# Loads in two groups, joined feed-forward turns, latent strips awaited quad by quad, and a causal mask moved to TensorE

## Chip, cores and metric

The kernel runs on one core of one Trainium2 chip. The metric is device time of one execution in microseconds (us), the median of three runs. TensorE is PE, its weight loads PEld; VectorE is DVE, ScalarE ACT, GpSimd POOL, and SyncE, which issues DMAs, SP.

## What is computed

Six residual blocks on x of 8 sequences × 512 tokens × 128 channels, all in float32:

```
x = x + 0.5 * ffn0(layernorm(x))     # gate, two relu^2 experts and one gated expert, routed per token
x = x + attention(layernorm(x))      # 16 heads of 64, causal
x = x + 0.5 * ffn0(layernorm(x))
x = x + 0.5 * peer(layernorm(x))     # product keys, top 16 of 4096 experts, 8 heads
x = x + latent(layernorm(x))         # 16 heads of 8, causal, over a latent of 64
x = x + 0.5 * peer(layernorm(x))
```

In `latent`, `attn = where(causal, q_lat · c_kv / sqrt(8), -inf)`, then a softmax over the keys and a weighted sum of `c_kv`.

## The kernel before

`build` runs `load_and_prepare`, then a stage for each block: `ffn_a`, `att`, `ffn_b`, `peer_a`, `lat`, `peer_b`. x stays in SBUF (`x_all`) throughout. A stage is one or more program blocks. In a block each engine has its own instruction list, semaphores order them, and every engine waits at the block's end for all the others. `stage.clear` is a small block that resets semaphores.

**Loads.** `load_and_prepare` has one list of loads. SP issues every second one (L2000), ACT the rest (L2044). PE and ACT then wait for all of them and form the latent weights in six small matmuls (L2014 to L2024) with ACT copies (L2031, L2035). The first feed-forward stage starts after that block.

**Feed-forward.** `ffn0_stage` works by turns: while the experts of one sequence run on PE (L394, L396, L401, L417, L420), the front of the next (norms, gate, attention-like mix, routing) runs beside them, over 12 steps. Two sequences are held at a time. `sequences(turns)` makes one block with a `stage.clear` behind it, and is called three times: once with the front of sequence 0 alone, once inside a hardware loop of three rounds with two turns each, and once with the last two turns:

```python
sequences([(None, (0, 0))])
with nc.Fori(0, SEQS // LANES - 1) as pair:
    sequences([((0, pair * 2), (1, pair * 2 + 1)), ((1, pair * 2 + 1), (0, pair * 2 + 2))])
sequences([((0, SEQS - 2), (1, SEQS - 1)), ((1, SEQS - 1), None)])
```

Between `att` and `ffn_b` a block loads two tables for `peer_a` (L2064, L2065) and waits for both.

**Latent.** `latent_stage` is one block. A quad is 4 heads of one sequence (`QUADS` = 4 per sequence, 32 in all), a step one tile of 128 queries of a quad (i = 0 to 3; 128 steps). In step n PE makes the scores of 4 heads (L1149), each a matmul over one group of 32 rows of the array, so that the four run side by side; (i+1)·128 keys are scored. DVE adds the causal mask and takes the negative maximum, one instruction for each head (L1072). In the step of i = 0 the maxima of the quad before are turned on PE (`shift`, L1192) and added to the queries (L1082). Five steps later PE makes the scores again, turned, with the shift in them (L1162, heads 0 to 2 and then head 3), adds the mask with one more matmul for each head (identity by mask, 128 columns, bf16, L1168), ACT takes the exponential (L1239), and at i = 2 PE mixes the values (L1202). Bank 7 is shared by `xn`, `query`, `key`, `values`, `shift`, `mix` and `back` (`side_uses`). The scores of step n wait for the maxima of step n−1, head by head.

The heads lie in strips that SP copies from `all_key_t` and `all_query_t`: 32 DMAs for each sequence, and the first step of a sequence waits for all 32 (`STRIP_LOADS`). SP begins only when POOL has filled the strip tiles (`filled` ≥ 11). POOL's list at the start: six memsets, then the `rstd` of the first sequence, on which DVE's normalise (L129) waits, then four memsets of one partition each.

Of the kernel before, what the change touches and what calls it, by code (L numbers as in the profile page):

```python
# [144 lines left out]
def ffn0_stage(nc, name, x_all, banks, w):  # L145
# [6 lines left out]
    with ExitStack() as ctx:  # L152
# [76 lines left out]
        def sequences(turns):  # L229
# [3 lines left out]
            def tokens(of, t):  # L233
                return x_all[:, bass.ds(of * TILES + t, 1), :].rearrange("p o c -> p (o c)")
# [277 lines left out]
        sequences([(None, (0, 0))])  # L512
        with nc.Fori(0, SEQS // LANES - 1) as pair:
            sequences([((0, pair * 2), (1, pair * 2 + 1)), ((1, pair * 2 + 1), (0, pair * 2 + 2))])
        sequences([((0, SEQS - 2), (1, SEQS - 1)), ((1, SEQS - 1), None)])
# [437 lines left out]
def latent_stage(nc, name, x_all, psum, w):  # L953

    with ExitStack() as ctx:
# [39 lines left out]
        strips_ready = stage.sem("strips_ready")  # L995
# [35 lines left out]
        STRIP_LOADS = 2 * 4 * QUADS * 16  # L1031

        with nc.Block() as block:

            @block.sync
            def _(sp):
                sp.wait_ge(filled, 11)
                for seq in range(SEQS):
                    sp.wait_ge(side_kept, side_at["key", seq] + 1)
                    if seq >= 2:  # L1040
                        sp.wait_ge(again_ready, 4 * STEPS * (seq - 1))
                    for k in range(QUADS):
                        for g in range(4):
# [3 lines left out]
                                         all_key_t[of, :]).then_inc(strips_ready, 16)  # L1047
                            sp.dma_start(query_strip(seq, k)[rows, :],
                                         all_query_t[of, :]).then_inc(strips_ready, 16)
                sp.wait_ge(strips_ready, STRIP_LOADS * SEQS)  # L1050

            @block.vector
            def _(dve):
# [11 lines left out]
                def largest(n):  # L1065
# [3 lines left out]
                    for g in range(4):  # L1069
                        dve.wait_ge(scores_ready, 4 * n + g + 1)  # L1070
                        made = banks[g][:, 0:(i + 1) * P]
                        nc.vector.tensor_tensor_reduce(made, made, w["causal_wide"][:, SEQ - (i + 1) * P:SEQ],  # L1072
                                                       -1.0, -MASKED, ALU.add, ALU.min,
                                                       shift[:, quad % 2, i, g * ROWS:g * ROWS + 1])\
                            .then_inc(max_ready, 1)
# [27 lines left out]
                dve.wait_ge(filled, 11)  # L1103
# [16 lines left out]
            def _(pool):  # L1120
                nc.gpsimd.memset(shift, 0.0).then_inc(filled, 1)
                for home in strip_homes:
                    nc.gpsimd.memset(home, 0.0).then_inc(filled, 1)
                nc.gpsimd.memset(key_strips[:], 0.0).then_inc(filled, 1)
                norm.gpsimd(nc, pool, 1)
                pool.wait_ge(norm.rstd_ready, 1)
                for g in range(4):
                    pool.wait_ge(filled, 6 + g)
                    nc.gpsimd.memset(key_strips[g * ROWS:g * ROWS + 1, :, :, :], 1.0).then_inc(filled, 1)
                pool.wait_ge(filled, 10)  # L1130
                nc.gpsimd.memset(values[:], 0.0).then_inc(filled, 1)
                pool.wait_ge(filled, 11)
                nc.gpsimd.memset(values[:, :, :, LAT_HEAD::SLOT], 1.0).then_inc(filled, 1)
# [6 lines left out]
            def _(pe):  # L1140
                def scores(n):
                    i, k, seq = n % TILES, n // TILES % QUADS, n // STEPS
                    if n % STEPS == 0:
                        pe.wait_ge(strips_ready, STRIP_LOADS * (seq + 1))
                    for g in range(4):
                        if n:
                            pe.wait_ge(max_ready, 4 * (n - 1) + g + 1)
# [4 lines left out]
                                         stop=True).then_inc(scores_ready, 1)  # L1152
# [19 lines left out]
                def side(what, at):  # L1172
# [16 lines left out]
                    if what == "shift":  # L1189
                        pe.wait_ge(max_ready, 4 * TILES * (at + 1))  # L1190
# [3 lines left out]
                    if what == "mix":  # L1194
                        seq, k = divmod(at, QUADS)
                        pe.wait_ge(exp_ready, 4 * TILES * (at + 1))
                        if at == 0:
                            pe.wait_ge(filled, 12)
# [32 lines left out]
            def _(act):  # L1231
# [12 lines left out]
                def keep(what, at):  # L1244
# [6 lines left out]
                    if what == "query":  # L1251
                        if at >= 1:
                            act.wait_ge(strips_ready, STRIP_LOADS * at)
# [900 lines left out]
```

## Time and profile before

| | |
|---|---|
| three runs | 5205.26, 5216.25, 5217.12 us; median 5216.25 |
| profiled execution | 5211.65 us, span 5209.6 us |
| busy shares of the span | PE 85%, PEld 32%, DVE 69%, ACT 67%, POOL 46% |
| mean granted TensorE clock | 0.938 of full speed |
| first instruction of `ffn_a`, `att`, `ffn_b` on DVE | 29.1, 278.0, 1215.1 us |
| first instruction of `peer_a`, `lat` on DVE | 1467.3, 2999.4 us |

A busy share is a mean over stages with different limits; each part of the change is read in its own stage. The granted clock is given as a share of 2.4 GHz; 0.50 is the lower of TensorE's two levels, 1.2 GHz. "Idle before" in a row is the time that the engine stood still before that instruction, with what ended it; "PEq L91" or "L2060" there is a block's end.

### The profile page before, as it was taken

The page shows a single profiled execution, that of the slowest core. Times are in us where ns is not written, and L with a number is a line of the kernel's source. Part 1 is how long each engine was busy: PE and PEld are TensorE (multiplying, and loading weights), DVE is VectorE, ACT ScalarE, POOL GpSimd, SP SyncE. Part 2 cuts the span into 40 slices and gives each one's busy share as a digit, 9 for nine tenths or more (in the row PEclk, how much of TensorE's full clock was granted, in tenths as well). Part 3 has the DMA queues.
Part 4 walks back from the last instruction along what each step waited for, and adds up shares of the span by engine and source line. Part 5 has one row for each costly group of instructions (what it writes and reads, how often), then busy time and mean ns, then how long its engine had stood idle before and what let it go on. Part 6 is the DMA issues. An engine that isn't in the chain of part 4 may idle for free. (4 is left out here: it accounts for less than half of the span.)

```text
span 5209.6 us, 76808 instructions
## 1 busy us (share of the span) xinstructions
PE 4407.5 (85%) x24684; PEld 1643.1 (32%) x24952; DVE 3570.4 (69%) x13030; ACT 3475.9 (67%) x5306; POOL 2416.2 (46%) x1627
## 2 busy tenths in 40 slices
PE   6889998897858888888888869999588888888887
PEld 3534444444522222222222134444222222222221
DVE  4656666665667777777777834544577777777787
ACT  2246666663319888888888713333288888888887
POOL 1144445541117558557756420000185576568564
PEclk9989999998969999999999968888699999999999
DMA  1000000000000000000000000000000000000000
GB/s 51 0 5 1 1 1 1 1 1 9 0 1 1 1 1 1 1 1 1 1 1 1 1 9 8 7 9 5 1 1 1 1 1 1 1 1 1 1 1 17
DMA packets 21102, 19.17 MB, mean 4 GB/s; under 512 B 8496, under 2 KB 16752, under 8 KB 20720
## 3 DMA queue, kind: packets, MB, share of 16 engines
q1 hardware_dynamic: 17360, 12.24, 1.0%
q8 instruction: 195, 3.19, 0.3%
q10 hardware_dynamic: 3360, 2.20, 0.1%
q14 instruction: 187, 1.53, 0.1%
HBM read 8.14 MB, written 2.10 MB: 2 GB/s over the span
## 5 line engine op out<-in xcount | busy, mean ns | idle before, releaser
L1852 ACT ACTIVATE peer_a_weight<-psum 128x1024 f32<-128x1024 f32 x1024 | 994.5, 1033 | 203.1 <-PE psum L1713 199.3
L1852 ACT ACTIVATE peer_b_weight<-psum 128x1024 f32<-128x1024 f32 x1024 | 994.6, 1034 | 202.8 <-PE psum L1713 199.0
L1617 DVE SCALAR_TENSOR_TENSOR peer_a_weight<-psum,peer_a_weight 128x1024 f32<-128x1024 f32 x595 | 714.0, 1219 | 298.1 <-ACT peer_a_weight L1852 295.8
L1617 DVE SCALAR_TENSOR_TENSOR peer_b_weight<-psum,peer_b_weight 128x1024 f32<-128x1024 f32 x595 | 713.9, 1219 | 297.9 <-ACT peer_b_weight L1852 295.7
L1713 PE MATMUL psum<-peer_b_split_t,table 128*128 128x512 bf16 x1915 | 555.6, 383 | 80.9 <-DVE peer_b_weight L1617 45.4
L1713 PE MATMUL psum<-peer_a_split_t,table 128*128 128x512 bf16 x1915 | 557.7, 385 | 77.6 <-DVE peer_a_weight L1617 42.3
L1736 PE MATMUL psum<-peer_a_weight,w_expert 128*32 128x512 f32 x4096 | 549.7, 609 | 11.7 <-ACT peer_a_mixed L1863 11.7
L1736 PE MATMUL psum<-peer_b_weight,w_expert 128*32 128x512 f32 x4096 | 548.5, 608 | 11.7 <-ACT peer_b_mixed L1863 11.7
L1676 POOL TENSOR_SCALAR peer_b_mask<-peer_b_weight 128x1024 bf16<-128x1024 f32 x170 | 473.6, 2786 | 180.4 <-ACT peer_b_weight L1852 171.4
L1676 POOL TENSOR_SCALAR peer_a_mask<-peer_a_weight 128x1024 bf16<-128x1024 f32 x170 | 473.0, 2782 | 181.1 <-ACT peer_a_weight L1852 172.1
L682 DVE CUSTOM_DVE_ANT_0 psum<-psum,w_causal_wide 128x128 f32<-128x128 f32 (+3 forms) x512 | 252.8, 494 | 308.9 <-PE psum L844 308.2
L1072 DVE CUSTOM_DVE_ANT_0 psum<-psum,w_causal_wide 128x384 f32<-128x384 f32 (+3 forms) x512 | 236.1, 524 | 320.8 <-PE psum L1149 320.5
L1239 ACT ACTIVATE lat_probs_t<-psum 128x256 f32<-128x256 f32 (+3 forms) x512 | 196.1, 437 | 374.8 <-PE psum L1168 374.8
L914 ACT ACTIVATE att_probs<-psum,att_neg_max 128x128 f32<-128x128 f32 (+3 forms) x512 | 271.6, 531 | 238.8 <-DVE att_neg_max L682 233.1
L1679 POOL TENSOR_TENSOR peer_a_weight<-peer_a_weight,peer_a_mask 128x1024 f32<-128x1024 f32 x170 | 363.5, 2138 | 14.2
L1679 POOL TENSOR_TENSOR peer_b_weight<-peer_b_weight,peer_b_mask 128x1024 f32<-128x1024 f32 x170 | 363.5, 2138 | 14.2
L1713 PEld LDWEIGHTS psum<-peer_a_split_t,table 128*128 128x128 bf16 x2048 | 156.0, 98 | 599.7 <-DVE peer_a_weight L1617 223.7
L1713 PEld LDWEIGHTS psum<-peer_b_split_t,table 128*128 128x128 bf16 x2048 | 155.6, 98 | 600.9 <-DVE peer_b_weight L1617 226.8
L1873 ACT ACTIVATE peer_b_below<-psum 128x1024 bf16<-128x1024 f32 x259 | 266.5, 1029 | 30.3 <-PE psum L1713 29.3
L1873 ACT ACTIVATE peer_a_below<-psum 128x1024 bf16<-128x1024 f32 x259 | 266.4, 1029 | 30.3 <-PE psum L1713 29.3
L1162 PE MATMUL psum<-w_att_Wv,lat_key_strips 32*128 32x512 f32 (+3 forms) x1024 | 250.7, 579 | 15.2 <-ACT lat_probs_t L1239 15.2
L663 DVE TENSOR_SCALAR att_probs<-att_probs,att_inverse 128x128 f32<-128x128 f32 (+3 forms) x512 | 243.9, 476 | 21.7
(392 smaller groups left out, 7084.9 us busy)
## 6 DMA issues: line engine op xcount, KB each, us to landing
lat_key_strips<-lat_all_key_t SPq DMA_DIRECT2D x128, 16.0 KB
out<-x_all SPq DMA_DIRECT2D x1, 2048.0 KB, 8.7
w_V<-in_V ACTq DMA_DIRECT2D x1, 512.0 KB, 9.2
w_att_Wq<-in_att_Wq ACTq DMA_DIRECT2D x1, 512.0 KB, 6.7
w_att_Wv<-in_att_Wv ACTq DMA_DIRECT2D x1, 512.0 KB, 7.7
w_K<-in_K SPq DMA_DIRECT2D x1, 512.0 KB, 7.7
w_att_Wk<-in_att_Wk SPq DMA_DIRECT2D x1, 512.0 KB, 7.5
w_att_Wo<-in_att_Wo SPq DMA_DIRECT2D x1, 512.0 KB, 8.9
```

What stands on the lines that cost most here:

```text
L663: nc.vector.tensor_scalar(row, row, inverse[:, k], None, ALU.mult).then_inc(probs_ready, 1)
L682: nc.vector.tensor_tensor_reduce(scores, scores, w["causal_wide"][:, SEQ - width(s):SEQ], -1.0, -MASKED, ALU.add, ALU.min, neg_max[:, s % ...
L914: nc.scalar.activation(probs[:, s % RING, 0:width(s)], banks[SCORES[s % DEPTH]][:, 0:width(s)], ACT.Exp, bias=neg_max[:, s % RING:s % RING ...
L1072: nc.vector.tensor_tensor_reduce(made, made, w["causal_wide"][:, SEQ - (i + 1) * P:SEQ], -1.0, -MASKED, ALU.add, ALU.min, shift[:, quad % ...
L1162: nc.tensor.matmul(banks[TURNED_SCORES[v % DEPTH]][:, 0:(TILES - j) * P], key_strips[rows, seq % 2, quad % QUADS, j * P:(j + 1) * P], shif ...
L1617: nc.vector.scalar_tensor_tensor(e, pair_banks(p), 0.0, e, ALU.is_ge, ALU.mult).then_inc(dve_weight, 1)
L1676: nc.gpsimd.tensor_scalar(mask[:], e, 1.0, None, ALU.is_ge).then_inc(pool_mask, 1)
L1679: nc.gpsimd.tensor_tensor(e, e, mask[:], ALU.mult).then_inc(pool_weight, 1)
L1713: last = nc.tensor.matmul(pair_banks(p)[:, k, :], w["table"][:, h + k, c, :], split_t[:, p // SLOTS % 2, h + k, :], start=True, stop=True)
L1736: last = nc.tensor.matmul(banks[MIX_BANK][32 * k:32 * (k + 1), :], w["expert"][:, c, :], weight[:, p % RING, k % 2, :], start=(c == 0), st ...
L1852: nc.scalar.activation(weight[:, p % RING, :, :], pair_banks(p), ACT.Exp).then_inc(ready, 1)
L1873: nc.scalar.activation(below[:, nth % 2, :, :], pair_banks(p), ACT.Relu, scale=-STEEP).then_inc(below_ready, 1)
```

## The change

- Loads come in two groups with a semaphore each. The first (x and what `ffn_a` reads) is split between SP and ACT; the second (20 DMAs) is issued by SP behind its share of the first, in the same block, which waits for the first group alone. The latent weights are made in a block of their own, `prepare`, between `ffn_a` and `att`.
- `ffn0_stage` is one block with nine turns, without the loop.
- The wait for the two tables of `peer_a` moves behind `ffn_b`.
- In `lat`, POOL makes `rstd` first; the memsets follow, those of the first two strip tiles ahead, and the key strips are filled with ones as a whole. Each quad's strips have a semaphore, and its first step waits for these 8 DMAs.
- The mask of the first scores is added on PE by four matmuls behind the four of the scores (L1152 of the changed kernel), and DVE takes the maxima of two heads with one `reduce_max` over two banks.

```diff
@@ ffn0_stage
-        sequences([(None, (0, 0))])
-        with nc.Fori(0, SEQS // LANES - 1) as pair:
...
+        sequences([(None, (0, 0))]
+                  + [((n % LANES, n), ((n + 1) % LANES, n + 1) if n + 1 < SEQS else None)
+                     for n in range(SEQS)])
@@ latent_stage, sync
-                sp.wait_ge(filled, 11)
                 for seq in range(SEQS):
+                    if seq < 2:
+                        sp.wait_ge(filled, (3, 9)[seq])
                     sp.wait_ge(side_kept, side_at["key", seq] + 1)
+                    for ready in strips_ready:
+                        sp.wait_ge(ready, STRIP_LOADS * seq)
@@ latent_stage, vector, largest
-                    for g in range(4):
-                        dve.wait_ge(scores_ready, 4 * n + g + 1)
-                        made = banks[g][:, 0:(i + 1) * P]
-                        nc.vector.tensor_tensor_reduce(made, made, w["causal_wide"][:, SEQ - (i + 1) * P:SEQ],
...
+                    for pair in range(2):
+                        dve.wait_ge(scores_ready, 2 * n + pair + 1)
+                        nc.vector.reduce_max(shift[:, quad % 2, i, 2 * ROWS * pair:2 * ROWS * (pair + 1):ROWS],
+                                             psum[:, 2 * pair:2 * pair + 2, 0:(i + 1) * P], AX_X,
+                                             negate=True).then_inc(max_ready, 1)
@@ latent_stage, tensor, scores
+                    if i == 0:
+                        pe.wait_ge(strips_ready[k], STRIP_LOADS * (seq + 1))
                     for g in range(4):
-                        if n:
-                            pe.wait_ge(max_ready, 4 * (n - 1) + g + 1)
+                        if n and g % 2 == 0:
+                            pe.wait_ge(max_ready, 2 * (n - 1) + g // 2 + 1)
...
+                    for g in range(4):
+                        last = nc.tensor.matmul(banks[g][:, i * P:(i + 1) * P], w["ident_bf"],
+                                                w["causal_bf"], start=False, stop=True)
+                        if g % 2 == 1:
+                            last.then_inc(scores_ready, 1)
@@ load
+            sp.dma_start(x_all[:], ins["x"].rearrange("(t p) c -> p t c", p=P)).then_inc(loaded, 16)
+            for target, source in loads[0::2]:
+                sp.dma_start(target, source).then_inc(loaded, 16)
+            for target, source in later:
+                sp.dma_start(target, source).then_inc(loaded_later, 16)
+            sp.wait_ge(loaded, 16 * (len(loads) + 1))
@@ build
+            x_all, w, loaded_later, all_loaded = load(nc, ctx, tmp, ins)
+            ffn0_stage(nc, "ffn_a", x_all, banks, w)
+            prepare(nc, ctx, banks, w, loaded_later, all_loaded)
...
+        ffn0_stage(nc, "ffn_b", x_all, banks, w)
+        with nc.Block() as block:
+
+            @block.sync
+            def _(sp):
                 sp.wait_ge(loaded_late, 2 * 16)
```

**PE between two rounds of the feed-forward loop** (L455 is the routing of the last front, L394 the first matmul of the next turn). Before:

```order
L420 MATMUL psum<-w_W,ffn_a_trans_t 128x128
L455 MATMUL psum<-w_route,ffn_a_h_t 128x7 x4
L245 UNCONDITIONAL_BRANCH
L513 REGISTER_ALU
L513 COMPARE_AND_BRANCH
L388 UNCONDITIONAL_BRANCH
```

With the change, at the same place:

```order
L420 MATMUL psum<-w_W,ffn_a_trans_t 128x128
L455 MATMUL psum<-w_route,ffn_a_h_t 128x7 x4
L394 MATMUL psum<-ffn_a_state_t,w_W 128x512
L396 MATMUL psum<-ffn_a_h_t,w_W 128x512
L401 MATMUL psum<-ffn_a_h_t,w_K 128x512 x6
```

The branches are a block's end, the reset and the loop; the next turn's matmuls now follow the routing.

**POOL at the start of the latent stage.** Before:

```order
L1121 MEMSET w_att_Wo 128x1024
L1123 MEMSET w_K 128x1024
L1123 MEMSET w_V 128x1024
L1123 MEMSET w_att_Wq 128x1024
L1123 MEMSET w_att_Wk 128x1024
L1124 MEMSET lat_key_strips 128x4096
L141 TENSOR_TENSOR lat_rstd<-lat_var_eps,minus_half 128x4
L1129 MEMSET lat_key_strips 1x4096 x4
L1131 MEMSET lat_values 128x2176
```

With the change:

```order
L141 TENSOR_TENSOR lat_rstd<-lat_var_eps,minus_half 128x4
L1124 MEMSET lat_key_strips 128x2048
L1126 MEMSET w_K 128x1024
L1126 MEMSET w_V 128x1024
L1128 MEMSET w_att_Wo 128x1024
L1129 MEMSET lat_values 128x2176
L1131 MEMSET lat_values 128x136
```

`rstd` comes first, the four memsets of one partition are gone, and `filled` reaches 3 after the third memset.

**PE in the latent stage**, the second quad's first step and the step after it (L1195 turns the shift, L1165 and L1171 are the second scores and their masks), with the change:

```order
L1147 MATMUL psum<-lat_key_strips,w_K 128x128 x4
L1152 MATMUL psum<-w_causal_wide,w_ident_bf 128x128 x4
L1195 MATMUL psum<-w_ident,w_att_Wo 128x128 x4
L1147 MATMUL psum<-lat_key_strips,w_K 128x256 x4
L1152 MATMUL psum<-w_causal_wide,w_ident_bf 128x128 x4
L1165 MATMUL psum<-w_att_Wv,lat_key_strips 128x512 x3
L1171 MATMUL psum<-w_causal_t_bf,w_ident_bf 128x128 x3
```

Before, the L1152 rows were not there: the scores were followed at once by the transposes or by the second scores.

## Rows read from the trace of the kernel before

**Rows 1.** Timeline of the first 30 us (start us, us, engine, line, operation, [idle before])
```profile
1.72 6.65 SPq L2000 DMA_DIRECT2D w_Wv<-in_Wv  x1
...
19.71 0.43 SPq L2000 DMA_DIRECT2D w_o_t<-in_W_o_t  x1
24.57 1.06 ACT L2035 ACTIVATE w_att_Wq<-w_att_Wq 128x1024 f32<-128x1024 f32 x1 [9.37 <-DMA w_o_t<-in_W_o_t]
...
29.10 0.87 DVE L117 BATCH_NORM_STATS2 ffn_a_stats<-x_all 128x6 f32<-128x128 f32 x4 [29.10 <-PEq L1994]
```

**Rows 2.** Timeline of ffn_a: first matmul of turns 1, 2 and 3
```profile
54.01 2.04 PE L394 MATMUL psum<-ffn_a_state_t,w_W 128*128 128x512 f32 x2 [4.10 <-PEq L91]
...
82.23 1.12 PE L394 MATMUL psum<-ffn_a_state_t,w_W 128*128 128x512 f32 x2 [0.42 <-DVE ffn_a_y L270]
...
112.44 2.07 PE L394 MATMUL psum<-ffn_a_state_t,w_W 128*128 128x512 f32 x2 [4.76 <-PEq L91]
```

**Rows 3.** Windows, turn 2: stretch, us, busy PE, PEld, DVE, ACT, POOL, clock, DMA
```profile
82.20:108.10 25.90, 22.94 (x122) 15.25 (x122) 19.83 (x72) 8.20 (x14) 5.48 (x5) 1.00 0.00 1
```

**Rows 4.** Timeline, first instruction of att and of ffn_b on DVE
```profile
277.97 0.87 DVE L117 BATCH_NORM_STATS2 att_stats<-x_all 128x6 f32<-128x128 f32 x4 [0.86 <-PEq L91]
...
1215.12 0.87 DVE L117 BATCH_NORM_STATS2 ffn_b_stats<-x_all 128x6 f32<-128x128 f32 x4 [8.49 <-PEq L2060]
```

**Rows 5.** Timeline, start of the latent stage
```profile
3007.33 1.00 POOL L141 TENSOR_TENSOR lat_rstd<-lat_var_eps,minus_half 128x4 f32<-128x4 f32 x1
3008.37 7.27 DVE L129 TENSOR_SCALAR lat_xn<-x_all,lat_mean_var,lat_rstd 128x128 f32<-128x128 f32 x4 [7.14 <-POOL lat_rstd L141]
...
3022.35 0.59 ACT L1256 COPY lat_all_key_t<-psum 128x512 f32<-128x512 f32 x1 [2.16 <-PE psum L1184]
...
3024.65 0.78 SPq L1046 DMA_DIRECT2D lat_key_strips<-lat_all_key_t  x1
...
3046.06 0.62 SPq L1048 DMA_DIRECT2D w_V<-lat_all_query_t  x1
3048.11 0.51 PEld L1149 LDWEIGHTS psum<-lat_key_strips,w_K 32*128 32x128 f32 x8 [23.34 <-DMA w_V<-lat_all_query_t]
```

**Rows 6.** Timeline, PE in steps i = 3 and i = 0 of the latent stage
```profile
3227.10 1.14 PE L1149 MATMUL psum<-lat_key_strips,w_K 32*128 32x512 f32 x8
...
3228.06 0.60 PE L1162 MATMUL psum<-w_att_Wv,lat_key_strips 32*128 32x256 f32 x6
...
3228.59 0.34 PE L1168 MATMUL psum<-w_causal_t_bf,w_ident_bf 128*128 128x128 bf16 x3
...
3228.77 0.61 PE L1209 MATMUL psum<-w_ident,lat_out_t 128*128 128x128 f32 x4
...
3229.94 0.23 PE L1168 MATMUL psum<-w_causal_t_bf,w_ident_bf 128*128 128x128 bf16 x1
...
3230.10 0.75 PE L1149 MATMUL psum<-lat_key_strips,w_V 32*128 32x128 f32 x6
...
3231.02 0.48 PE L1149 MATMUL psum<-lat_key_strips,w_V 32*128 32x128 f32 x2 [0.17 <-DVE w_att_Wo L1072]
...
3231.45 0.66 PE L1192 MATMUL psum<-w_ident,w_att_Wo 128*128 128x128 f32 x4
```

**Rows 7.** Groups by line and shape, 3060 to 3560 us: DVE's mask and maximum, 512 keys
```profile
L1072 DVE CUSTOM_DVE_ANT_0 psum<-psum,w_causal_wide 128x512 f32<-128x512 f32 x104 | 68.8, 724 | 84.6 <-PE psum L1149 84.6
```

**Rows 8.** Windows, most of the latent stage (columns as in rows 3)
```profile
3060.00:3300.00 240.00, 225.75 (x1509) 110.19 (x1511) 117.33 (x493) 88.27 (x223) 3.02 (x3) 0.80 0.04 8
3300.00:3560.00 260.00, 245.27 (x1746) 122.52 (x1742) 130.41 (x545) 99.28 (x253) 3.02 (x3) 0.85 0.05 9
```

**Rows 9.** Windows, single steps: i = 0 and i = 1 of one quad, i = 1 of a later one
```profile
3230.10:3233.64 3.54, 3.12 (x25) 2.13 (x24) 3.12 (x16) 1.00 (x4) 0.00 (x0) 1.00 0.00 0
3233.64:3239.18 5.54, 5.54 (x24) 2.11 (x23) 1.64 (x8) 1.85 (x4) 0.00 (x0) 0.69 0.00 0
...
3605.07:3608.82 3.75, 3.02 (x22) 1.28 (x21) 1.64 (x8) 1.85 (x4) 0.00 (x0) 1.00 0.00 0
```

More of the change, by code:

```diff
@@ L994, in latent_stage @@
         xn_ready = stage.sem("xn_ready")
-        strips_ready = stage.sem("strips_ready")
+        strips_ready = [stage.sem(f"strips_ready_{k}") for k in range(QUADS)]
         scores_ready = stage.sem("scores_ready")
@@ L1932, in load_and_prepare, with load @@
     x_all = sb("x_all", [P, SEQS * TILES, DIM])
-    loads = [(x_all[:], ins["x"].rearrange("(t p) c -> p t c", p=P))]
-    def load(key, shape, source, dt=F32):
+    loads = []
+    later = []
+    def load(key, shape, source, dt=F32, loads=later):
         t = sb("w_" + key, shape, dt)
@@ L1954, in load_and_prepare @@
     load("att_Wo", [P, PAIRS, DIM], ins["att_Wo"].rearrange("(g p) c -> p g c", p=P))
-    load("ident", [P, P], ins["ident"])
+    load("ident", [P, P], ins["ident"], loads=loads)
     load("ident_bf", [P, P], ins["ident_bf"], BF16)
@@ L2047, in load_and_prepare, with scratch @@
-    return x_all, w
+    def scratch(key, shape, source=None):
+        t = tmp.enter_context(nc.sbuf_tensor(key, shape, F32))
+        w[key] = t[:]
+        if source is not None:
+            later.append((t[:], source))
+    scratch("w_dq", [LATENT, DIM], ins["W_dq"])
+    scratch("w_uq_t", [LATENT, DIM], ins["W_uq_t"])
+    scratch("w_dkv", [LATENT, DIM], ins["W_dkv"])
+    scratch("w_uk", [DIM, LATENT], ins["W_uk"])
+    scratch("w_uv", [DIM, LATENT], ins["W_uv"])
+    scratch("w_o_t", [DIM, DIM], ins["W_o_t"])
@@ new lines, in load, with _ @@
+    scratch("dq_uq_t", [DIM, DIM])
+    scratch("k_eff_t", [LATENT, DIM])
+    scratch("uv_o", [LATENT, DIM])
+    loaded = ctx.enter_context(nc.semaphore("loaded"))
+    loaded_later = ctx.enter_context(nc.semaphore("loaded_later"))
+    with nc.Block() as block:
[7 more added lines that the diff above has]
+            sp.wait_ge(loaded, 16 * (len(loads) + 1))
+        @block.gpsimd
+        def _(pool):
+            nc.gpsimd.memset(minus_half[:], -0.5)
+        @block.scalar
+        def _(act):
+            for target, source in loads[1::2]:
+                act.dma_start(target, source).then_inc(loaded, 16)
@@ L2066, in _ @@
                     .then_inc(loaded_late, 16)
+        ffn0_stage(nc, "ffn_b", x_all, banks, w)
+        with nc.Block() as block:
+            @block.sync
+            def _(sp):
                 sp.wait_ge(loaded_late, 2 * 16)
-        ffn0_stage(nc, "ffn_b", x_all, banks, w)
         peer_stage(nc, "peer_a", x_all, psum, w)
```

159 lines of the change are left out of this document (62 added, 97 removed).

## Prediction, made before the changed kernel ran

> **What bounds the kernel now.** I read the windows by stage first, then the timeline at each place that the change touches, then groups and single steps of the latent stage. Five places matter. At the start all engines wait for every load: SP's last issue is at 19.71 us, the loads are in at 24.57, the latent weights take until DVE begins at 29.10 [rows 1]. In the feed-forward, PE stands 4.76 us at a round of the loop but 0.42 us between the two turns inside one [rows 2]. Before `ffn_b` DVE waits 8.49 us for a load, where an ordinary change of stage costs 0.86 [rows 4]. The latent stage's first score runs at 3048.11, some 49 us after the stage began; DVE waited 7.14 us for `rstd`, and SP's 32 issues last from 3024.65 to 3046.06 [rows 5]. From there PE sets the pace: busy 225.75 of 240 us and 245.27 of 260 [rows 8], so what is added to PE there costs time. It is also not at full clock there: 0.80 and 0.85. That is the open question of this change.
>
> **Loads and latent weights.** SP has 19 issues before and 29 with the change. Its last ended at 20.14; ten more at 0.43 us with 0.05 between them end at 24.6, if SP's queue stalls no more than before. It stalled 6.65 us behind x [rows 1], and the large loads that were ACT's now stand behind x on one queue, so another stall of that size, to 31.3, is the other end. The block ends when SP has issued all, though only the first group is waited for. I take 2 us of stall: DVE starts at 26.9, 2.2 us earlier. The latent weights leave that place (24.57 to 28.8, 4.2 us) and come back behind `ffn_a` at the same price plus one change of block, 0.86: +5.1. Sum **+3 us** (+0.6 to +7.6): this part gives nothing, because the products only move along the same path.
>
> **Joined turns.** PE keeps its order; only the branches go. Between rounds 4.76 falls to 0.42: 4.3 us. The turn behind a round also runs slower: 82.23 − 54.01 = 28.2 us against 25.9 for turn 2, which has the full clock [rows 2, 3]; behind the stop the clock was at its lower level. So 6.6 us for each of three rounds, and 4.10 − 0.42 = 3.7 at the first, whose turn stays cold behind a thin front: 23.5 for a stage, **−47 us** for two. If the clock fell all the same, it would be −33. The address of x becomes a constant; I cost that at nothing, as DVE waits for PE there anyway.
>
> **The wait ahead of `ffn_b`.** 8.49 becomes the ordinary 0.86 plus two issues (0.8): −6.8. The new block behind `ffn_b` costs 0.9, and its loads have had some 250 us. **−5.9 us** (−5 to −7.6).
>
> **Start of the latent stage.** DVE's `var_eps` was ready at 3008.37 − 7.14 = 3001.2. With `rstd` first, normalise can start at 3002.4 instead of 3008.37. It took 7.27 us for four small tiles beside POOL's 3.5 us memsets [rows 5]; the memsets beside it are now shorter, so I take 4 (ends: 0 and 7.27). Normalise ends at 3006.4 instead of 3015.64; the keys came 7.3 us behind it (3022.94): 3013.7. SP issued 1.7 us later: 3015.4. POOL's first three memsets cover 3 us from 3002.4, so `filled` = 3 is met by then. PE waits for 8 issues and no longer for 32, at (3046.06 − 3024.65)/31 = 0.69 each; the last landed 2.05 us after its issue: 3015.4 + 4.8 + 2.05 = 3022.3, **−26 us** (−22 to −30). The next quad's strips come 5.5 us later, sooner than PE is through four steps. What is late next is DVE and PE work of the first quads.
>
> **Masks on PE.** Rows 6 price them. Three masks last from 3228.59 to 3228.77, 0.06 us each at full clock. Turning from row-group matmuls to full-width ones costs 0.10: two passes of 256 columns need half of the 0.96 us between L1149 and L1162, 0.43 with the rounding of the start, and the masks began 0.53 after. Turning back costs 0.10 again (one mask at 3229.94, scores at 3230.10). A step with i = 1 to 3 gains 4 × 0.06 + 0.20 = 0.44 us; at i = 0 transposes follow and the turn is paid already: 0.24. That is 1.56 for a quad, 50 us for 32.
>
> Some comes back. At i = 0, PE's four heads wait one by one for DVE's maxima of i = 3: 3230.10 to 3231.45 is 1.35 us, where four heads side by side need a third [rows 6]. DVE's work does not grow: two reductions over 1,024 elements, at the pace of the instruction that goes (724 ns for 512), are 2.9 us at most, four of those are 2.9 too [rows 7]; a reduction over PSUM of this size is in no row, so the other end is half of that. DVE starts 0.3 us later in the step (two masks lie ahead of its first wait) and ends about where it did. PE arrives 0.44 us later, so its wait is filled by the masks and the heads pair up: 0.6 us back, which I take for three quads of four: −14. **+36 us** (+50 with nothing back).
>
> The Trainium skill ("TensorE: Matmul & The Clock Gate", section "LDWEIGHTS (loading the stationary operand)") puts a load of 128 columns at 128/1.2 = 107 ns, and its section "The mechanism" lets a load run beside a matmul of another row group only. By that, an estimate from the page, each mask would cost 107 + 53 = 160 ns and the masks 51 us more than I take. The three masks within 0.18 us [rows 6] disagree.
>
> **The clock.** From 3060 to 3560 the lower level cost up to 240 × 0.20 + 260 × 0.15 = 87 us [rows 8]. In the quads I looked at, it comes right behind a step i = 0: that step has 1.00, the next 0.69 [rows 9]. That step i = 1 took 5.54 us, a later one at 1.00 took 3.75. What PE did before each fall was the step in which it waits for DVE and streams only 128 columns. The change puts four full-width matmuls into exactly this step, takes half of its wait out, and adds such matmuls to every other step. No row shows the clock with them. Below, nothing comes back; above, all 87. I take three quarters, **−65 us**, since the falls hang on one kind of step, and that step of 3.54 us gets 0.24 us more of matmuls and loses some 0.4 us of waiting. A loss by the clock is the last case below.
>
> **Sum.** +3 − 47 − 5.9 − 26 + 36 − 65 = −105 us. The profiled execution took 5211.65, so 5107. The median of the runs shown is 4.6 us above it, within the uncertainty. I count 0.3%, some 16 us, as what a measurement can tell from no change.
>
> **Rivals.**
> 1. *The falls stay.* Then the masks also cost twice in the slow stretches, 6 us more: 5211.65 − 76 + 36 + 6 = 5178. For it: the granted clock is low in this stage although PE is 94% busy [rows 8], and the scores of 128 columns stay as short as they were. Against: falls come behind one kind of step, the one that is filled most.
> 2. *Masks paid one by one, slower than before.* If each of the four pays its own turn of width, as the lone mask of head 3 does (0.10 + 0.06 + 0.10 = 0.26 us), a step gains 1.04, 133 us over 128 steps, 119 after what DVE's wait gives back; with the falls staying, 5211.65 − 76 + 119 = 5255. It decides from some 0.70 us for a step. Against: three in a row are at 0.06 already. The skill's rule on loads leads this way as well, to 0.64 us without the turns.
> 3. *The turns do not close up*, the change not doing what it says: routing and squares still stand between turns, and only part of the gap goes. Then −47 becomes −10: 5144. Against: inside a round the same engines pass the same seam with 0.42 us [rows 2].
>
> **How the numbers follow.** The forecast has 0.60 (by itself 5070 to 5150: clock return 43 to 87, loads, start). Falls that stay have 0.22 (5178), turns that do not close 0.08 (5144), dear masks 0.06 (5255, or near 5190 with the clock returned). The last 0.04 is for a clock that stays at its lower level through the whole latent stage, over 5300. The range 5065 to 5185 leaves out the dear masks, that tail and the ends of the forecast. Faster by over 0.3% takes in the forecast, the rivals at 5178 and 5144: 0.90. Within 0.3%: 0.04. Slower: 0.06.
>
> **What would show it.** Right: `ffn_a` starts near 27 us and `att` some 5 us behind `ffn_a`'s end; L394 follows L455 within 1 us at every turn, and `ffn_a` and `ffn_b` last some 24 us less each; the first score comes 23 us into the latent stage; in the latent windows the granted clock is above 0.92 and steps i = 1 take some 4.2 us in place of 5.54; the maxima cost DVE under 2.9 us at i = 3. Wrong: clock near 0.83 and steps i = 1 near 6 us (rival 1); more than 0.1 us between masks (rival 2); L394 still behind a gap of 3 us (rival 3). The forecast fails most easily on the clock, its one term without a row of its own.

## The result, and the profile after

The changed kernel takes **5132.23 us** (median of 4 runs, 5122.29 to 5139.68), beside 5216.68 us for the kernel before on the same chip: ratio 0.9847, 95% interval 0.9831 to 0.9863. Its profiled execution took 5132.56 us, with a span of 5130.8. The forecast was 5107, in a range of 5065 to 5185. The kernel before was also met at 5205 to 5245 us in the comparisons below, at a granted clock of 0.937 to 0.940 at the lower end and 0.932 to 0.935 at the upper; only the lower end has a trace, so sizes are read stage by stage from the profiled executions, and a ratio beside them can count up to some 25 us that no edit made.

| from the first or last DVE instruction of a stage | predicted | before to after, us |
|---|---|---|
| start of `ffn_a` | −2.2 | 29.10 to 24.51: −4.6 |
| latent weights between `ffn_a` and `att` | +5.1 | 0.86 to 4.18: +3.3 |
| `ffn_a` and `ffn_b` by themselves | −47 | −25.6 and −23.6: −49.2 |
| wait ahead of `ffn_b`, and the block behind it | −5.9 | −6.1 and +0.4: −5.7 |
| latent stage: start | −26 | 48.7 to 25.4: −23.3 |
| latent stage: masks, maxima and clock together | −29 | −1.7 |
| `att`, `peer_a`, `peer_b` | 0 | +1.3, −0.4, +1.5 |

Timeline of the changed kernel, the starts that answer to [rows 1, 2, 4] (start us, us, engine, line, operation, [idle before]):

```profile
23.58 0.43 SPq L2006 DMA_DIRECT2D w_o_t<-in_W_o_t  x1
24.51 0.87 DVE L117 BATCH_NORM_STATS2 ffn_a_stats<-x_all 128x6 f32<-128x128 f32 x4 [24.51 <-PEq L1998]
...
72.66 1.13 PE L394 MATMUL psum<-ffn_a_state_t,w_W 128*128 128x512 f32 x2 [0.43 <-DVE ffn_a_y L270]
...
98.32 1.12 PE L394 MATMUL psum<-ffn_a_state_t,w_W 128*128 128x512 f32 x2 [0.42 <-DVE ffn_a_y L270]
...
251.14 0.87 DVE L117 BATCH_NORM_STATS2 att_stats<-x_all 128x6 f32<-128x128 f32 x4 [4.18 <-PEq L2026]
...
1183.49 0.87 DVE L117 BATCH_NORM_STATS2 ffn_b_stats<-x_all 128x6 f32<-128x128 f32 x4 [2.39 <-PEq L2073]
```

SP's queue has no second long stall: its last issue ends at 24.0 and DVE starts 0.5 us behind it. Each turn follows the one ahead after 0.42 us, where every second one had waited 4.76 us.

The start of the latent stage, which answers to [rows 5]:

```profile
2945.70 1.01 POOL L141 TENSOR_TENSOR lat_rstd<-lat_var_eps,minus_half 128x4 f32<-128x4 f32 x1 [6.38 <-DVE lat_var_eps L122]
...
2946.74 8.51 DVE L129 TENSOR_SCALAR lat_xn<-x_all,lat_mean_var,lat_rstd 128x128 f32<-128x128 f32 x4 [1.12 <-POOL lat_rstd L141]
...
2962.61 0.78 SPq L1048 DMA_DIRECT2D lat_key_strips<-lat_all_key_t  x1
...
2969.54 0.81 PE L1147 MATMUL psum<-lat_key_strips,w_K 32*128 32x128 f32 x8 [4.87 <-DMA w_K<-lat_all_query_t]
```

`rstd` is awaited for 1.12 us instead of 7.14, and PE waits for 8 copies. Normalise, though, takes 8.51 us beside POOL's memsets, longer than the 7.27 of before, so the first score comes 25.4 us into the stage and not 23.

PE in steps i = 3 and i = 0, which answers to [rows 6] (the masks are L1152):

```profile
3089.39 1.14 PE L1147 MATMUL psum<-lat_key_strips,w_att_Wk 32*128 32x512 f32 x8
3090.46 0.40 PE L1152 MATMUL psum<-w_causal_wide,w_ident_bf 128*128 128x128 bf16 x4
3090.79 0.71 PE L1165 MATMUL psum<-w_att_Wv,lat_key_strips 32*128 32x256 f32 x6
3091.43 0.34 PE L1171 MATMUL psum<-w_causal_t_bf,w_ident_bf 128*128 128x128 bf16 x3
3091.61 0.60 PE L1212 MATMUL psum<-w_ident,lat_out_t 128*128 128x128 f32 x4
```

From the first score to L1171 is 2.04 us, against 1.49 of before: the four masks cost this step 0.55 us. Their own stretch is 0.33 of it; the rest is in the two passes of scores, 1.07 in place of 0.96 and 0.64 in place of 0.53, which followed each other directly before. A quad at full clock, without a wait and without a product in its step i = 1 (the query, key or value product of the next sequence, which quads 1 to 3 carry there), takes 3.06 + 4.29 + 5.60 + 3.54 = 16.49 us; before, 3.54 + 3.75 + 5.16 + 3.00 = 15.45. Such a quad is called clean below. So i = 0 gives 0.48 us back in every quad, the other three steps cost 0.54, 0.44 and 0.54, and 32 quads cost 33 us.

Groups by line and shape, which answer to [rows 7]; the second row is a companion of the instruction in [rows 7] in the kernel before, one for each head:

```profile
L1074 DVE TENSOR_REDUCE w_att_Wo<-psum 128x2 f32<-128x1024 f32 x54 | 63.7, 1221 | 121.0 <-PE psum L1152 121.0
```
```profile
L1072 DVE DVE_READ_ACCUMULATOR2_ANT w_att_Wo<- 128x1 f32 x428 | 60.7, 142 | 0.0
```

Two reductions are 2.4 us at most. They release PE's first two heads of i = 0 together, where the heads had come one by one.

The windows that answer to [rows 8] and [rows 9] (stretch, us, busy PE, PEld, DVE, ACT, POOL, clock, DMA):

```profile
3060.00:3300.00 240.00, 230.17 (x1765) 107.03 (x1762) 100.61 (x186) 89.84 (x226) 3.02 (x3) 0.89 0.04 8
3300.00:3560.00 260.00, 247.90 (x1981) 117.76 (x1978) 114.13 (x200) 99.44 (x256) 2.01 (x2) 0.92 0.04 7
...
3092.93:3095.99 3.06, 2.81 (x29) 2.03 (x28) 2.31 (x7) 1.00 (x4) 0.00 (x0) 1.00 0.13 27
3095.99:3100.46 4.47, 4.47 (x33) 2.33 (x32) 1.29 (x2) 1.85 (x4) 0.00 (x0) 1.00 0.13 24
3056.46:3064.64 8.18, 8.18 (x27) 2.71 (x27) 1.29 (x2) 1.85 (x4) 0.00 (x0) 0.50 0.00 0
```

The clock rose from 0.80 and 0.85 to 0.89 and 0.92, not to full. Behind i = 0 of most quads it no longer falls: i = 1 takes 4.47 us where it took 5.54. But the last row is a step i = 1 too, all of it at the lower level.

Where it falls shows when a sequence is cut into its four quads (a clock of 0.77 is 2 × 0.23 of the stretch at the lower level). Before, sequence 1:

```profile
3114.45:3136.86 22.41, 19.29 (x125) 9.11 (x124) 12.62 (x56) 6.60 (x17) 1.01 (x1) 0.77 0.00 1
3136.86:3155.02 18.16, 17.49 (x124) 8.45 (x123) 7.43 (x30) 7.56 (x19) 0.00 (x0) 0.81 0.00 1
3155.02:3172.26 17.24, 16.82 (x124) 8.30 (x123) 8.76 (x37) 7.08 (x18) 0.00 (x0) 0.90 0.05 10
3172.26:3189.52 17.26, 16.84 (x130) 9.17 (x129) 8.77 (x37) 7.08 (x18) 0.00 (x0) 0.90 0.12 23
```

After, sequence 3:

```profile
3179.88:3198.51 18.63, 16.18 (x142) 7.98 (x142) 10.88 (x29) 6.61 (x17) 1.01 (x1) 1.00 0.01 1
3198.51:3222.75 24.24, 23.90 (x140) 9.88 (x140) 6.71 (x9) 7.56 (x19) 0.00 (x0) 0.65 0.00 1
3222.75:3239.39 16.64, 16.39 (x139) 7.81 (x139) 7.56 (x13) 7.08 (x18) 0.00 (x0) 1.00 0.06 11
3239.39:3256.07 16.68, 16.43 (x145) 8.49 (x145) 7.58 (x13) 7.08 (x18) 0.00 (x0) 1.00 0.12 23
```

Before, quad 0 spent 2 × 0.23 × 22.4 = 10 us at the lower level, quad 1 2 × 0.19 × 18.2 = 7, quads 2 and 3 together 7. In quad 0 the clock fell right behind the step i = 0, as in the quad of [rows 9] (windows of before, sequence 2, i = 0 and i = 1 of quad 0):

```profile
3189.52:3193.06 3.54, 3.12 (x26) 2.13 (x25) 3.47 (x19) 1.00 (x4) 0.00 (x0) 1.00 0.00 0
3193.06:3199.23 6.17, 5.54 (x21) 2.06 (x21) 2.61 (x16) 1.85 (x4) 1.01 (x1) 0.50 0.00 1
```

In quad 1 it fell earlier, some 1.7 us into the step i = 0, which followed the longest wait of PE (timeline of before, end of quad 0 of sequence 1):

```profile
3135.49 0.66 PE L1180 MATMUL psum<-w_ident,lat_xn 128*128 128x128 f32 x4 [2.07 <-DVE lat_y L1092]
```

So 17 of the 24 us in a sequence stood behind steps i = 0 and 7 behind that wait. The change clears quads 2 and 3 and, in the sequence shown, quad 0, and makes quad 1 worse: 2 × 0.35 × 24.2 = 17 us by itself. The wait ahead of quad 1 is shorter, but still there (timeline of the changed kernel, end of quad 0 of sequence 1):

```profile
3048.93 1.22 DVE L1074 TENSOR_REDUCE w_att_Wo<-psum 128x2 f32<-128x1024 f32 x1
3050.06 0.25 DVE L1091 RECIPROCAL lat_inverse<-psum 128x16 f32<-128x16 f32 x1
3050.34 0.29 DVE L1093 TENSOR_TENSOR lat_y<-psum,lat_inverse 128x128 f32<-128x128 f32 x1
...
3050.69 0.65 PE L1183 MATMUL psum<-w_ident,lat_xn 128*128 128x128 f32 x4 [1.47 <-DVE lat_y L1093]
```

The transposes of the next sequence's `xn` need PE's eighth bank, which DVE empties only after its maxima. The step takes 5.67 us instead of 3.54: 1.47 of wait and 0.66 of transposes.

### The profile page after: what moved, and what is told of

Read it like the earlier page. It is cut to its first block and busy times, and to the rows that moved or that the text cites. A ratio compares the mean times of both kernels' runs of the same rounds, so it can differ in the third digit from the quotient of the medians.

```text
span 5130.8 us, 76846 instructions
## 1 busy us (share of the span) xinstructions
PE 4404.1 (86%) x25196; PEld 1630.1 (32%) x25464; DVE 3525.4 (69%) x12262; ACT 3475.5 (68%) x5306; POOL 2403.5 (47%) x1624
## 5 line engine op out<-in xcount | busy, mean ns | idle before, releaser
L1074 DVE TENSOR_REDUCE w_att_Wo<-psum 128x2 f32<-128x256 f32 (+3 forms) x256 | 199.4, 821 | 339.1 <-PE psum L1152 337.9
L843 PE MATMUL psum<-att_query_key_t 64*128 64x128 f32 (+3 forms) x1024 | 215.5, 494 | 41.5 <-ACT att_query_key_t L894 41.4
```

What stands on the lines that cost most here:

```text
L843: nc.tensor.matmul(banks[SCORES[(s + k) % DEPTH]][:, 0:width(s)], query_key_t[half, pair % 2, 0, i * P:(i + 1) * P], query_key_t[half, pai ...
L1074: nc.vector.reduce_max(shift[:, quad % 2, i, 2 * ROWS * pair:2 * ROWS * (pair + 1):ROWS], psum[:, 2 * pair:2 * pair + 2, 0:(i + 1) * P], AX_X,
```

## The experiments

The runs on the latent stage are compared over its sequences 1 to 6 (24 quads, from the first score of quad 4 to that of quad 28), where nothing of the start or end is left. A fall is a stretch at the lower level that begins in these sequences; long ones last over 7 us.

| kernel | us | clock | falls (long) |
|---|---|---|---|
| before | 450.45 | 0.84 | 24 (6) |
| changed | 447.91 | 0.91 | 7 (4) |
| e3_masks | 452.24 | 0.90 | 7 (5) |
| e5_xn | 398.80 | 1.00 | 0 |
| e7_double | 447.51 | 0.95 | 5 (2) |
| e8_mask0 | 372.24 | 1.00 | 1 (0) |
| e10_xn_late | 385.79 | 1.00 | 0 |
| e11_hybrid_xn | 433.16 | 0.86 | 9 (9) |
| e12_hybrid | 469.61 | 0.81 | 17 (12) |
| e13_dve0 | 419.53 | 0.91 | 10 (4) |

**e1_turns**, joined turns alone.

```diff
-        sequences([(None, (0, 0))])
-        with nc.Fori(0, SEQS // LANES - 1) as pair:
+        sequences([(None, (0, 0))]
+                  + [((n % LANES, n), ((n + 1) % LANES, n + 1) if n + 1 < SEQS else None)
```

> The kernel before with the joined turns alone. Theory A (the gap and the cold turn behind it are what the loop costs, and they go wherever the turns are joined): each of the two feed-forward stages is some 25 us shorter, as they were in the changed kernel (25.6 and 24.2 us between the first and the last DVE instruction), so -50 us (-45 to -53), near 5166. Rival B (the shorter feed-forward came from the loads and weights that were moved away, and routing still stands between turns): -10 us.

5163.97 us, ratio 0.9871 (0.9843 to 0.9899). `ffn_a` to `att` lasts 224.0 us instead of 248.9 and `ffn_b` to `peer_a` 227.3 instead of 252.2: −24.9 each, and the span is 49.3 shorter. Theory A holds; the clock in `ffn_a` is 0.98. The windows of the two stages:

```profile
28.87:252.85 223.98, 190.24 (x976) 125.03 (x976) 159.20 (x569) 66.93 (x113) 43.43 (x40) 0.98 0.00 1
1193.76:1421.01 227.25, 189.30 (x976) 124.52 (x976) 159.21 (x569) 66.93 (x113) 46.97 (x41) 0.96 0.00 1
```

**e2_start**, `rstd` first and strips by quad alone.

```diff
-                    if n % STEPS == 0:
-                        pe.wait_ge(strips_ready, STRIP_LOADS * (seq + 1))
+                    if i == 0:
+                        pe.wait_ge(strips_ready[k], STRIP_LOADS * (seq + 1))
```

> The kernel before with the new start of the latent stage alone (rstd first, strips awaited by quad), masks still on DVE. Theory A (all of the earlier first score stays to the end of the stage): first score about 25 us into the stage, total -23 us (-19 to -26). Rival B (the second quad then waits for its strips or for DVE, and half is given back): -10 to -14 us, with PE's longest waits of the stage's first 60 us on the strips of quads 1 to 3.

5192.71 us, ratio 0.9911 (0.9894 to 0.9927). The latent stage lasts 646.2 us instead of 669.3, −23.1, with the first score at 25.9: all of the gain stays, and theory A holds.

**e3_masks**, masks on PE and maxima by pairs alone.

```diff
-                    for g in range(4):
-                        dve.wait_ge(scores_ready, 4 * n + g + 1)
+                    for pair in range(2):
+                        dve.wait_ge(scores_ready, 2 * n + pair + 1)
```

> The kernel before with the masks on PE and the maxima by pairs alone. Theory A (the masks cost about 1.04 us for a quad, 33 us in all, and take away only the falls of the clock behind the steps i = 0 of quads 2 and 3; those at quads 0 and 1 stay and are longer, because PE still waits for DVE's work on the earlier quad before it turns xn): -2 us, between -10 and +6. Theory B (the prediction's: most of the 87 us that the lower clock cost comes back): -29 us. Theory C (masks are paid and the clock gives nothing): +33 us.

5217.47 us, ratio 0.9957 (0.9940 to 0.9973). The latent stage is 7.0 us longer than before, 676.3, with five long falls at quad 1 in six sequences. By the traces that is theory A, a little over its range (+7.0 for +6), and not B or C; but quad 0, where A had the falls stay, keeps only two short ones. By the ratio the run gains 22 us (14 to 31), which B's −29 would fit, because 12 of the 13 runs of before beside it took 5235 to 5245 us. Which stage loses those 25 us no trace shows, so B is out only against the kernel as it was traced.

**e4_loads**, the loads and the latent weights alone.

```diff
-        ffn0_stage(nc, "ffn_b", x_all, banks, w)
+        ffn0_stage(nc, "ffn_a", x_all, banks, w)
+            prepare(nc, ctx, banks, w, loaded_later, all_loaded)
```

> The kernel before with the two groups of loads, the latent weights behind the first feed-forward, and the wait ahead of the second feed-forward moved behind it. Theory A (as in the two traces): first DVE instruction 4.6 us earlier, latent weights back between the first feed-forward and the attention for 3.3 us, the wait ahead of the second feed-forward 6.1 us shorter, one block more for 0.9: -6.5 us (-3 to -9), which the clock of the looped turns may blur. Rival B (the loads only move their time: the transfers of the later group slow the first feed-forward): 0 or slower, with PE's idle time in the first turn of the first feed-forward longer than before.

5232.56 us, ratio 0.9981 (0.9969 to 0.9993); the span of its profile is 5.9 us shorter. DVE starts 4.5 us earlier, the latent weights cost 4.22 − 0.86 = 3.4, DVE's wait ahead of `ffn_b` is 2.04 instead of 8.49. `att` itself was 6.8 us longer in this execution and the latent stage 4.4 shorter, in code that is the same. Theory A holds.

**e5_xn**, the changed kernel with the transposes of `xn` away from DVE's wait.

```diff
-            if i == 1 and k >= 1 and seq + 1 < SEQS:
+            if i == 1 and seq + 1 < SEQS:
...
-            if i == 3 and k == 0 and seq + 1 < SEQS:
-                uses.append(("xn", seq + 1))
...
-        MOMENTS, NORM = 0, 2
+        MOMENTS, NORM = 8, 10
```

> The changed kernel with the transposes of xn moved from the step i = 3 of quad 0, where they wait for DVE behind the earlier quad's result, to the step i = 1 of quad 0, which had no product in PE's eighth bank; the moments and the normalisation run six steps earlier. Theory A (the falls of the clock at quads 0 and 1 come from that wait and from that empty slot): the wait of some 2.1 us goes, the long falls of quad 1 and the short ones of quad 0 go in sequences 0 to 6, a sequence takes 68 to 69 us in place of 70.3 to 78.8, and the total is -45 us (-35 to -52), near 5087. Theory B (the falls come whatever stands there, about one for every 70 us): only the wait goes, -15 us, and falls of 17 us are still seen once in two sequences.

5080.10 us, ratio 0.9732 (0.9698 to 0.9766); the latent stage lasts 591.3 us instead of 644.3, −53.0. The whole stretch, and i = 0 and i = 1 of one quad 1:

```profile
3035.48:3434.28 398.80, 390.99 (x3362) 192.40 (x3361) 193.47 (x354) 169.97 (x432) 5.04 (x5) 1.00 0.05 9
3051.97:3055.03 3.06, 2.81 (x29) 2.04 (x28) 2.31 (x7) 1.00 (x4) 0.00 (x0) 1.00 0.02 5
3055.03:3059.47 4.44, 4.44 (x27) 1.66 (x26) 1.29 (x2) 1.85 (x4) 0.00 (x0) 1.00 0.00 0
```

No fall is left in these six sequences, and theory A holds. Of the 49.1 us, 6 × 2.13 = 13 are the step that held the wait (1.47) and the transposes (0.66), and 36 the falls. The run changes two things at once, as its theory A has it: the wait goes, and the step i = 1 of quad 0, which had no product, gets the four transposes. The four long falls of the changed kernel begin within 3 us of the end of that wait, the three short ones in the step i = 2 of quad 0, behind the step without a product.

**e6_lastseq**, unused products in the last sequence.

```diff
-            if i == 1 and k >= 1 and seq + 1 < SEQS:
+            if i == 1 and k >= 1 and n < ALL:
```

> The changed kernel with one query, key and value product more in the last sequence, whose results nothing reads, so that the steps i = 1 of its quads 1 to 3 have the full-width product that those of the other sequences have. Theory A (a quad falls to the lower clock in its step i = 2 when the step i = 1 had no such product): the steps i = 2 of quads 1 to 3 of the last sequence take 5.6 us in place of 8.77, 7.13 and 7.18, the steps i = 1 take 0.15 us more, and the stage is some 6 us shorter although PE does more. Theory B (the last sequence falls for another reason): the stage is 0.5 us longer, with the falls where they were.

One run, 5122.78 us. Step i = 2 of the last sequence's quad 1, in the changed kernel and here:

```profile
3506.78:3515.55 8.77, 8.77 (x57) 3.02 (x57) 1.82 (x2) 1.85 (x4) 0.00 (x0) 0.61 0.00 0
```
```profile
3501.76:3507.36 5.60, 5.60 (x57) 2.34 (x57) 1.83 (x2) 2.33 (x5) 0.00 (x0) 1.00 0.00 0
```

Quads 1 to 3 have no fall in the last sequence now; quad 0, which got no product, still has one (7.18 us). More work on PE took 6.3 us less in those three steps, 0.5 us of it paid in the steps i = 1, and theory A holds. The stage is 11.1 us shorter in all; the other 5 come from sequences 1 to 6, where the code is that of the changed kernel and this execution has three long falls for four.

**e7_double**, every mask twice.

```diff
-                    for g in range(4):
+                    for nth in range(8):
+                        g = nth // 2
```

> The changed kernel with every mask of the first scores added twice on PE. It prices one mask matmul, and asks whether more full-width work keeps the clock. Theory A (0.06 us for one at the full clock, and the falls at quad 1 hang on the wait for DVE, which stays): four more a step are 0.24 us, +31 us over 128 steps, less what DVE's wait hides at i = 0 and 3, so +15 to +31. Theory B (a mask costs its load and its columns one after the other, 0.16 us): +50 to +82. Theory C (the added work fills the step enough to keep the clock at quad 1 too): 0 to -25, with no fall longer than 4 us.

5127.99 us, ratio 0.9824 (0.9786 to 0.9861): no slower than the changed kernel. Clean steps are 0.22 us longer (4.44 to 4.66, 5.60 to 5.83), 0.055 for a mask; theory B falls. What the masks cost, fewer falls gave back: five in six sequences, two of them long, and none in the last sequence. Theory A has the price right, theory C the clock in part.

**e8_mask0**, masks for i = 0 alone; the maxima for i = 1 to 3 leave out the diagonal tile.

```diff
-                    for g in range(4):
+                    for g in range(4 if i == 0 else 0):
...
-                                             psum[:, 2 * pair:2 * pair + 2, 0:(i + 1) * P], AX_X,
+                                             psum[:, 2 * pair:2 * pair + 2, 0:max(i, 1) * P], AX_X,
```

> The changed kernel with the first scores' mask left out for i = 1 to 3, where the maximum is then taken over the earlier tiles of keys only (the diagonal tile is left out of the maximum; the softmax itself keeps its mask in the second scores). 12 of the 16 masks of a quad go, with their turns of width. Theory A (the masks of i = 1 to 3 cost 0.44 to 0.54 us each but are also what keeps the clock behind i = 0): steps i = 1 to 3 are shorter by 1.5 us a quad at the full clock, but falls come back in the step i = 1 of most quads, 1.0 to 1.6 us each: -5 to -25 us. Theory B (the clock is held by the masks of i = 0 alone): -49 us, with falls only where the changed kernel has them.

5032.22 us, ratio 0.9634 (0.9602 to 0.9665); 98 us less in the latent stage, more than either theory had. Clean quads are 1.73 us shorter, 55 in all, and the falls at quad 1 are gone as well, although PE still waits there (7.6 us in six waits, against 8.8). Theory A falls: without the masks of i = 1 to 3 the clock holds. But the maxima are shorter here as well, so the run does not say which of the two cleared quad 1.

**e11_hybrid_xn** and **e12_hybrid**, masks on PE for i = 0 alone and DVE's old masked maxima for the rest, with `xn` moved and not.

```diff
+                    for pair in range(2 if i == 0 else 0):
...
+                    for g in range(4 if i else 0):
+                        dve.wait_ge(scores_ready, 4 * n + g + 1)
```

> The kernel with xn moved, with the masks on PE for i = 0 alone; for i = 1 to 3 DVE masks and takes the maximum head by head, as before the change. Nothing is left out. Theory A (masks of i = 0 remove the falls, masks of i = 1 to 3 only cost): steps of 3.0 to 3.5, 3.9, 5.16 and 3.0 us, no long falls, the stage near 547 us against 591 in e5_xn, total near 5033 (5025 to 5045). Theory B (falls come back behind i = 0 without the masks of the other steps): steps i = 1 of 5.0 to 5.5 us in the full sequences, total 5065 to 5085.

> The changed kernel with the masks on PE for i = 0 alone and DVE's masked maxima for i = 1 to 3, and xn where the change has it, so that PE still waits for DVE there (about 2.7 us, with the maxima of four heads ahead). Theory A (the long falls of quad 1 need the masks in the steps i = 1 to 3 as well as that wait, since the run with the masks of i = 0 alone had the wait and none of them): no fall of over 7 us at quad 1, the stage near 566 us, total near 5052 (5042 to 5060). Theory B (the wait alone brings them, and the run with the masks of i = 0 alone escaped by its shorter maxima): falls of 7 to 17 us at quad 1 in half of the sequences or more, total 5065 to 5100.

5124.23 us, ratio 0.9821 (0.9782 to 0.9859), and 5155.17 us, ratio 0.9868 (0.9827 to 0.9909). Theory A falls in both, and they are slower than theory B had them. Windows of e11_hybrid_xn, i = 0 and i = 1 of one quad:

```profile
3116.27:3120.10 3.83, 3.41 (x30) 2.33 (x29) 2.91 (x10) 1.00 (x4) 0.00 (x0) 0.95 0.00 0
3120.10:3127.43 7.33, 7.33 (x24) 2.54 (x23) 1.64 (x8) 1.85 (x4) 0.00 (x0) 0.50 0.00 0
```

With the four masks in the step i = 0, but DVE's maxima head by head ahead of it, PE's scores are spread over 1.13 us again from the start of the first to that of the last (0.49 in the changed kernel), the step takes 3.7 us, and the clock falls at its end nine times. In e12_hybrid, where `xn` waits as well, it falls 17 times: ten times at the end of a step i = 0, six times behind that wait, once in a step i = 2. Beside e5_xn, e11_hybrid_xn changes two things, the maxima and the masks of i = 1 to 3. e8_mask0 lacks those masks too and has one fall, which speaks for the maxima; no run changes them alone.

**e10_xn_late**, e5_xn with the masks of i = 1 and 2 right ahead of the second scores' masks.

```diff
+                    if between is not None:
+                        masks(between)
                     for g in heads:
                         v = 4 * m + g
```

> The kernel with xn moved (the run e5_xn, which has no falls of the clock in sequences 0 to 6 and so shows plain prices), and in the steps i = 1 and 2 the masks of the first scores put behind the three second scores, right ahead of those scores' own masks: the same matmuls, one turn of width each way less in half of the steps. Theory A (turning from row-group matmuls to full-width ones and back costs 0.10 us each way): -0.20 us in 62 steps, -12 us against e5_xn, the steps i = 1 near 4.24 and i = 2 near 5.40. Theory B (the masks cost their own columns and the lost overlap, wherever they stand): within 3 us of e5_xn. Theory C (the maxima come too late for the next step's scores): slower than e5_xn by 5 to 15 us, with PE waiting for DVE ahead of the first scores.

**5059.79 us**, ratio 0.9694 (0.9657 to 0.9731): the fastest that computes everything. Steps i = 1 go from 4.44 to 4.12 and i = 2 from 5.60 to 5.38, the six sequences 13.0 us shorter. The same matmuls, so one turn of width each way, with the overlap that it breaks, is worth 0.22 to 0.32 us. Theory A holds. The Trainium skill ("TensorEngine Tiling (Array Packing)", section "Key Properties") says that a change of tiling mode drains the engine; this run agrees in that one change less each way saves 0.22 to 0.32 us a step.

**e13_dve0**, the other half: maxima by pairs, no masks on PE at i = 0.

```diff
-                    for g in range(4):
+                    for g in range(4 if i else 0):
...
+                    for g in range(0 if i else 4):
+                        dve.wait_ge(scores_ready, 4 * n + g + 1)
```

> The run e10_xn_late with the masks of i = 0 taken from PE and given back to DVE, head by head (0.32 + 0.14 us each); i = 1 to 3 keep masks on PE and maxima by pairs. Nothing is left out. It parts the two things that the change did to the step i = 0: four full-width masks put in, and a shorter wait for DVE's maxima of i = 3 (two of 1.22 us in place of four of 0.72 + 0.14). Theory A (the shorter wait is what keeps the clock behind i = 0, and the masks there are not needed for it): no falls in sequences 0 to 6, the step i = 0 some 0.2 us shorter, total 5052 (5047 to 5060). Theory B (the masks in the step i = 0 are needed as well, as the prediction had it): falls in the steps i = 1 of most quads, 1.3 to 3 us each, total 5090 to 5130.

5107.11 us, ratio 0.9764 (0.9724 to 0.9803). There are ten falls where e10_xn_late, the same kernel with those masks, has none; i = 0 and i = 1 of one quad, and all waits of PE over 24 quads:

```profile
3168.95:3172.33 3.38, 3.12 (x27) 2.10 (x26) 2.58 (x13) 1.00 (x4) 0.00 (x0) 0.86 0.00 0
3172.33:3179.13 6.80, 6.80 (x31) 3.19 (x30) 1.29 (x2) 1.85 (x4) 0.00 (x0) 0.50 0.00 1
```
```profile
PE psum L1181 <- ACT lat_probs_t L1263: 6.7, 26, 0.3
```

Theory B holds, though with falls in 10 of 24 quads and not in most, and fewer than before the change (24). No wait of PE for DVE stands in its list, the scores of i = 0 are spread over 0.56 us (0.49 in e10_xn_late), and the clock falls all the same: the masks in the step i = 0 are needed.

## Why the prediction came out as it did

**Loads and latent weights** (+3): measured −4.6 and +3.3. The stall that I put at 2 us of a possible 6.65 did not come, and the products behind `ffn_a` cost less than at the start. (Ten issues behind 20.14 at the prices given end at 24.9, not 24.6; the 26.9 in the sum follows from 24.9.)

**Joined turns** (−47): −49.2, and −49.3 alone. Both halves were there, the gap and the cold turn.

**The wait ahead of `ffn_b`** (−5.9): −5.7.

**Start of the latent stage** (−26): −23.3, and −23.1 alone. Normalise is the term that was off: put at 4 us, it took 8.51.

**Masks** (+36): near +33 from clean quads, less 0.6 us in each of seven waits for `xn`, +29. The sum was near, its parts less so. A step i = 1 to 3 costs 0.44 to 0.54 and not 0.44, as the passes around the masks grow (by 0.11 each in the step shown), which I read as lost overlap; at i = 0 more comes back, 0.48 net in every quad, where I had 0.6 − 0.24 in three of four. My 0.10 for a turn rested on 0.43 us as half of 0.96; half is 0.48, and the turn by that row 0.05, where e10_xn_late has 0.11 to 0.16 with the overlap. Rival 2 is out: 0.055 us a mask, in a row.

**The clock** (−65): this step failed. With the start and the masks taken out, it gave −25.0 + 23.3 − 29 = **−31 us** in the profiled execution. The prediction put it that "the falls hang on one kind of step". 17 of the 24 us in a sequence did, and the change cleared nearly all of them: behind i = 0 no fall is left in sequences 1 to 6, and three short ones stand a step later in quad 0. The other 7 us, at quad 1, stood behind a wait that the prediction put at nothing: PE's 2.07 us for DVE ahead of the `xn` transposes. That wait stayed, at 1.47, and in four of six sequences the stretch behind it lasted 17 us or more, in place of 6.8. So 7 falls cost 36 us (from e5_xn), where 24 had cost some 60 (450.45 less six waits of 2.73 and 24 clean quads of 15.56, which is 15.45 with 0.15 for a product in three quads of four). Why these stretches grew is open. With the wait moved, all of it came back in these six sequences: over the stage 31 + 53 − 15 = 69 us, near the 65 of the forecast.

Of the mechanism behind i = 0, full-width matmuls put in and DVE's wait made shorter, the first half is shown: e13_dve0 takes the masks away, and falls return with no listed wait for DVE. The second is argued: e11_hybrid_xn makes the wait longer again and falls return, but it also lacks the masks of i = 1 to 3. Rival 1 had nothing come back, and 31 us did. Falls stayed, but not for its reason: the scores of 128 columns are as short as they were, and e5_xn has no fall with them. Rival 3 is out: L394 follows within 0.43 us at every turn.

The other terms came 8 us better than put, the clock 34 worse: 5107 against 5132. That the total is no further off is in part luck, by those 8 us; and the 31 is one execution's, since e6_lastseq lost 5 us less in the same code.

Why PE falls behind a wait of 1.47 us in four of six sequences, and behind 1.27 (e8_mask0) in none, is not settled: that run also has shorter steps around it. The Trainium skill ("TensorE: Matmul & The Clock Gate", section "A second HAM failure mode: psum-queue depth-cycling") describes a clock that swings because PE idles briefly and often between groups of matmuls. The kernel before agrees: 0.84 with PE 94% busy (422.67 of 450.45 us) and the rest in 60 waits of at most 2.1 us. Not every such pause does it, as e5_xn has 30 waits of at most 0.3 us and no fall.

## What to carry to other kernels

Where the granted clock is below full in a busy stage, cut the stage into its repeating parts before pricing anything, sum the time at the lower level for each, and note behind what each such stretch begins: the part that was looked at may hold the smaller share, and two causes can stand in one mean. A wait ahead of such a stretch can be worth several times its own length: moving four transposes to a slot that needs no one's result was worth 53 us of the latent stage here, of which the step with the wait was 15. Masks as small full-width matmuls are cheap by themselves, and dearer by the turn of width around them, so they belong beside other full-width ones.

## What was not expected

- Work added to PE made it finish sooner: three products that nothing reads saved 6 us in the last sequence (one run), and 512 more masks cost nothing in the sum.
- A tensor normalise of four 128 × 128 tiles took 8.51 us beside POOL's memsets, where the same four take 1.1 (0.34 each, overlapping) later in the stage.
